# First stage without GpSimd, unnormalised exponentials stored, sums applied in the mixing, second values in a six-place ring

## What was changed

The second values, the scores of both batch elements and `Z` now live in one tile `big` of eight places of 16 rows: places 0 to 3 hold the scores of element 0, 4 to 7 those of element 1. Later places 0 to 5 are a ring for the second values and places 6 and 7 are `Z`, which so has two quarters and not four. GpSimd does nothing in the first stage. The softmax goes in 16 halves of a chunk, subtractions on VectorE alone, and the bare exponentials are stored, 128 partitions x 8 KB in one transfer. The inverse sums are turned and spread over partitions by TensorE into `norm`, and ScalarE applies them to the gathered result in the mixing, one head at a time. ScalarE in place of VectorE copies the `rv` chunks out of PSUM. The first two quarters of element 1's second values are loaded at the beginning of the mixing.

```diff
+YC = 16
+RV_SLOTS = 6
+def rv_slot(b, c):
+    return (b * (N // YC) + c) % RV_SLOTS
+def load_rv(eng, big, rv_d, b, c, done):
+    for half in range(2):
+        eng.dma_start(big[half * N:(half + 1) * N, rv_slot(b, c)], rv_d[b, :, c * YC:(c + 1) * YC, :]).then_inc(done, 16)
...
-    EXPS = {9: (0, 1), 10: (2, 3, 4), 11: (5, 6, 7)}
-    SUMS = {10: (0, 1), 11: (2, 3, 4), 12: (5, 6, 7)}
+    ORDER = (tuple(range(NC)), (4, 5, 6, 7, 0, 1, 2, 3))
+    PE_SUMS = (0, 5)
+    SUBS = {8: range(0, 6), 9: range(6, 13), 10: range(13, NHALF)}
+    EXPS = {9: range(0, 4), 10: range(4, 8), 11: range(8, 12), 12: range(12, NHALF)}
+    SUMS = {11: range(1, 8), 12: range(8, 12), 13: range(12, NHALF)}
+    STORES = {9: (0, 1), 10: (2, 3), 11: (4, 5), 12: (6, 7)}
...
# SyncE, first stage
+                    for k in STORES.get(j, ()):
+                        save(0, k)
+                    if j == max(SUMS):
+                        sp.wait_ge(att_out[0], 16 * NC)
+                        sp.wait_ge(dve_summed, NHALF - 1)
...
+                        for c in range(N // YC):
+                            load_rv(sp, big, rv_d, 0, c, rv_back)
+                for k in range(NC):
+                    save(1, k)
...
# TensorE, end of the first stage
+                norms(0)
...
+                norms(1)
...
# ScalarE, first stage
+                    exps = list(EXPS.get(j, ()))
+                    for k in exps[:3]:
+                        exponent(0, k)
+                    for g in range(2):
+                        act.wait_ge(rv_made, j * 2 + g + 1)
+                        reach(act, rv_out[j % 2], j // 2 * 16)
+                        nc.scalar.copy(rvs[:, j % 2, 2 * g:2 * g + 2, :], psP[:, g, :].rearrange("p (t d) -> p t d", t=2)).then_inc(rv_kept, 1)
+                        if g == 0:
+                            for k in exps[3:]:
+                                exponent(0, k)
...
# VectorE, end of the first stage
-                for c in DVE_SUBS[b]:
-                    nc.vector.tensor_tensor(part(b, c), part(b, c), over(top[:, b, :], AB), ALU.subtract).then_inc(dve_shifted, 1)
-                for c in DVE_SUMS[b]:
-                    add_up(b, c)
-                invert(b)
-                dve.wait_ge(inverted, B)
-                for c in DVE_MULS[b]:
-                    dve.wait_ge(exped, b * NC + c + 1)
-                    nc.vector.tensor_tensor(part(b, c), part(b, c), over(rden[:, b, :], AB), ALU.mult).then_inc(dve_normed, 1)
-            @block.gpsimd
-            def _(pool):
-                for b in range(B):
-                    pool.wait_ge(topped, b + 1)
-                    for c in POOL_SUBS[b]:
-                        nc.gpsimd.tensor_tensor(part(b, c), part(b, c), over(top[:, b, :], AB), ALU.subtract).then_inc(pool_shifted, 1)
-                    pool.wait_ge(inverted, b + 1)
-                    for c in POOL_MULS[b]:
-                        pool.wait_ge(exped, b * NC + c + 1)
-                        nc.gpsimd.tensor_tensor(part(b, c), part(b, c), over(rden[:, b, :], AB), ALU.mult).then_inc(pool_normed, 1)
+                for k in range(NHALF):
+                    subtract(1, k)
+                for k in range(2 * PE_SUMS[1] + 1, NHALF):
+                    add_up(1, k, 2 * PE_SUMS[1] + 1)
+                invert(1)
...
# mix_pairs
-        Z = mp.sb("Z", [P, NQ, YC, D])
+        Z = big[:, RV_SLOTS:RV_SLOTS + 2]
...
+                for c in (0, 1):
+                    load_rv(sp, big, rv_d, 1, c, rv_in[c])
...
+                for c in (2, 3):
+                    sp.wait_ge(z_dve, HEAD + (NH - 1) * NQ + c - 1)
+                    sp.wait_ge(z_pool, HEAD + (NH - 1) * NQ + c - 1)
+                    load_rv(sp, big, rv_d, 1, c, rv_in[c])
...
# TensorE, one pair
                     mix(n, s, 1)
-                    if not first:
-                        gather(n - 1, 1 - s)
                     if not last:
                         lv(n + 1, 1 - s)
+                    if not first:
+                        gather(n - 1, 1 - s, 0)
                     mix(n, s, 2)
+                    if not first:
+                        gather(n - 1, 1 - s, 1)
                     mix(n, s, 3)
...
# ScalarE, keep_o
-                    nc.scalar.copy(oS[:, s, :], psN[:, 0:D]).then_inc(o_kept, 1)
+                    for h in range(H):
+                        ins = nc.scalar.activation(oS[:, s, h * DK:(h + 1) * DK], psN[:, h * DK:(h + 1) * DK], ACT.Copy,
+                                                   scale=norm[:, n // NH, h // HG, h % HG, n % NH:n % NH + 1])
...
# VectorE and GpSimd, pair_products
-                        dve.wait_ge(z_used, HEAD + (n - 1) * NQ + c + 1)
+                        dve.wait_ge(z_used, HEAD + n * NQ + c - 1)
```

More of the change, by code:

```diff
@@ L158, in reach, with half, over @@
                 eng.wait_ge(sem, count)
[L160 to L177, removed]
+        def half(b, k):
+            r = ORDER[b][k // 2] * AB + k % 2 * (AB // 2)
+            return E[b][:, r:r + AB // 2, :]
+        def over(v):
+            return v.unsqueeze(1).broadcast_to([P, AB // 2, F])
         loads = [(ident[:, :], ident_d), (wrk[:, :, :], k_rows(w_rk)), (wrv[:, :, :], k_rows(w_rv)), (wlk[:, :, :], k_rows(w_lk)),
@@ L192, in load, with save @@
                         sp.dma_start(xl[c * N:(c + 1) * N, s], x[b, :, a].rearrange("x (t c) d -> c x t d", c=2)[c]).then_inc(xl_in[s], 16)
[L194 to L197, removed]
+                def save(b, k):
+                    sp.wait_ge(exped, b * NHALF + 2 * k + 2)
+                    c = ORDER[b][k]
+                    sp.dma_start(by_partition(att)[b, :, c * AB:(c + 1) * AB, :], E[b][:, c * AB:(c + 1) * AB, :]).then_inc(att_out[b], 16)
                 sp.dma_start(*loads[0]).then_inc(w_in, 16)
@@ L276, in _, with norms, exponent @@
                 pe.wait_ge(kept, NJ)
-                b = B - 1
-                for c in PE_SUMS[b]:
-                    pe.wait_ge(exped, b * NC + c + 1)
+                def norms(b):
+                    pe.wait_ge(inverted, b + 1)
+                    for h in range(HG):
+                        mm = pe.transpose(psT[0:N, 0, h * P:(h + 1) * P], rden[:, b, h * N:(h + 1) * N], ident[:, :])
+                    mm.then_inc(rden_turned, 1)
+                    pe.wait_ge(rdenT_kept, b + 1)
+                    pe.wait_ge(spread_made, 2)
+                    reach(pe, norm_kept, b)
+                    for c in range(2):
+                        mm = pe.matmul(psT[:, 1, 0:N * G * HG // 2], spread[:, c, :], rdenT[:, :, :].rearrange("y h (g n c) -> y c g h n", g=G, c=2)[:, c],
+                                       start=(c == 0), stop=(c == 1))
+                    mm.then_inc(norm_made, 1)
+                norms(0)
+                for k in range(PE_SUMS[1]):
+                    pe.wait_ge(exped, NHALF + 2 * k + 2)
+                    r = ORDER[1][k] * AB
                     for u in range(AB // 2):
-                        mm = pe.matmul(psS[:, 0, :], ident[:, :], E[b][:, c * AB + 2 * u:c * AB + 2 * u + 2, :].rearrange("p a f -> p (a f)"),
-                                       start=(c == PE_SUMS[b][0] and u == 0), stop=(c == PE_SUMS[b][-1] and u == AB // 2 - 1))
+                        mm = pe.matmul(psS[:, 0, :], ident[:, :], E[1][:, r + 2 * u:r + 2 * u + 2, :].rearrange("p a f -> p (a f)"),
+                                       start=(k == 0 and u == 0), stop=(k == PE_SUMS[1] - 1 and u == AB // 2 - 1))
                 mm.then_inc(pe_summed, 1)
+                norms(1)
             @block.scalar
             def _(act):
-                def exponent(b, c):
-                    wait_shifted(act, b, c)
-                    nc.scalar.activation(part(b, c), part(b, c), ACT.Exp, scale=float(DK) ** -0.5).then_inc(exped, 1)
+                def exponent(b, k):
+                    act.wait_ge(shifted, b * NHALF + k + 1)
+                    nc.scalar.activation(half(b, k), half(b, k), ACT.Exp, scale=float(DK) ** -0.5).then_inc(exped, 1)
                 def keep(j):
@@ L308, in _, with most @@
                 keep(NJ - 1)
-                for c in range(NC):
-                    exponent(B - 1, c)
+                keep_norms(0)
+                for k in range(NHALF):
+                    exponent(1, k)
+                keep_norms(1)
             @block.vector
             def _(dve):
-                def most(j, half):
+                def most(j, u):
                     b, i = j // NC, j % NC
-                    rows = [E[b][:, i * AB + 4 * u:i * AB + 4 * u + 4, :] for u in range(2)]
+                    rows = [E[b][:, i * AB + 4 * v:i * AB + 4 * v + 4, :] for v in range(2)]
+                    dve.wait_ge(kept, j + 1)
                     if i == 0:
-                        if half == 0:
-                            dve.wait_ge(kept, j + 1)
+                        if u == 0:
                             nc.vector.tensor_tensor(run[:, :, :], rows[0], rows[1], ALU.max).then_inc(maxed, 1)
                         return
```

(109 more changed lines are left out.)

114 lines of the change are left out of this document (55 added, 59 removed).

## The program it belongs to

```python
lk, rk, lv, rv = ((x @ W).reshape(b, n, n, H, DK) for W in (W_lk, W_rk, W_lv, W_rv))
scores = einsum('bxahd,bayhd->bxayh', lk, rk) / sqrt(DK)
att = softmax(scores, axis=2)                      # over a
o = einsum('bxayh,bxahd,bayhd->bxyhd', att, lv, rv)
# then a dense block with layer norms, full attention over 4096 tokens, and a recurrent layer
```

## The kernel as it stood

| what | us |
|---|---|
| median of 3 runs | 4137.0 (4132.11 to 4137.24) |
| the profiled execution's own time | 4140.06 |
| span of the profiled execution | 4138.3 |
| first product of the mixing begins | 383.5 |
| last product of the mixing begins | 1204.9 |
| VectorE busy between 1000 and 1050 | 49.15 |
| GpSimd busy between 1000 and 1050 | 50.00 |
| ScalarE busy between 1000 and 1050 | 38.42 |
| TensorE in a pair of the mixing: a quarter, the gather, the first values | 1.96, 1.96, 1.13 |
| DMA moved from 300 to 320, 320 to 340, 340 to 360 | 210, 164, 282 GB/s |
| a gather's result copied by ScalarE (128x256), mean | 0.394 (median) |

### One profiled run, no edit

One profiled execution on the slowest core, in us unless ns is written; L12 is line 12 of the kernel. 1 busy time (PEld: TensorE's weight loads), 2 busy tenths in 40 slices (PEclk: granted clock), 3 DMA queues, 4 the chain that ended last, 5 costly groups with the idle time before them and its releaser, 6 DMA issues. The chain is left out here.

```text
span 4138.3 us, 80479 instructions
## 1 busy us (share of the span) xinstructions
PE 3626.7 (88%) x29887; PEld 2981.7 (72%) x29887; DVE 2923.9 (71%) x4176; ACT 2330.6 (56%) x5708; POOL 1374.5 (33%) x730
## 2 busy tenths in 40 slices
PE   8873888688869997999999979999999787788897
PEld 5541666466648886888888878888888644688886
DVE  2657999799966774577777755777777644577787
ACT  2422777577754554566656655566666401477776
POOL 0355999799964552100000011000000000122254
PEclk9986999899989998999999999999999899999999
DMA  4355111411122333000000021000000133554565
GB/s 124 93 152 148 43 42 42 110 44 41 42 56 87 107 103 106 21 16 16 16 16 26 11 71 41 16 16 16 16 16 11 40 132 132 164 137 135 146 201 174
DMA packets 210637, 303.42 MB, mean 73 GB/s; under 512 B 18624, under 2 KB 156736, under 8 KB 209728
## 3 DMA queue, kind: packets, MB, share of 16 engines
q1 hardware_dynamic: 201152, 291.51, 23.6%
q10 hardware_dynamic: 9216, 8.39, 0.6%
HBM read 199.18 MB, written 100.66 MB: 72 GB/s over the span
## 5 line engine op out<-in xcount | busy, mean ns | idle before, releaser
L631 POOL TENSOR_TENSOR mp_Z<-mp_lvs,mx_rv 128x1280 f32<-128x1280 f32 (+1 forms) x256 | 796.1, 3615 | 63.1 <-ACT mp_lvs L554 38.5
L611 DVE TENSOR_TENSOR mp_Z<-mp_psL,mx_rv 128x2816 f32<-128x2816 f32 (+1 forms) x256 | 783.9, 3139 | 46.6 <-DMA mx_rv<-rv 25.1
L561 ACT ACTIVATE mp_cut<-mp_psO,mx_mask 128x128 f32<-128x128 f32 x2048 | 551.7, 406 | 155.1 <-PE mp_psO L504 155.1
L504 PE MATMUL mp_psO<-mp_Z,mp_pair 128*16 128x256 f32 x8192 | 502.7, 387 | 107.3 <-POOL mp_Z L631 94.9
L1198 PE MATMUL sv_psO<-at_v_hi,sv_p_hi 128*128 128x258 f32 x2048 | 583.2, 285 | 13.3 <-DVE sv_p_lo L1286 10.1
L1198 PE MATMUL sv_psO<-at_v_lo,sv_p_hi 128*128 128x258 f32 x2048 | 578.1, 282 | 0.0
L1198 PE MATMUL sv_psO<-at_v_hi,sv_p_lo 128*128 128x258 f32 x2048 | 577.6, 282 | 0.0
L504 PEld LDWEIGHTS mp_psO<-mp_Z,mp_pair 128*16 128x16 f32 x8192 | 338.5, 124 | 247.6 <-DVE mp_Z L611 136.0
L1217 ACT COPY sv_S<-sv_psS 128x512 f32<-128x512 f32 x512 | 300.8, 588 | 379.8 <-PE sv_psS L1172 265.7
L1261 DVE TENSOR_TENSOR sv_run<-sv_run,sv_S 128x512 f32<-128x512 f32 x448 | 314.5, 702 | 249.7 <-ACT sv_S L1217 249.1
L1286 DVE TENSOR_TENSOR sv_p_lo<-sv_S,sv_p_hi 128x512 fp32r<-128x512 f32 x512 | 354.0, 691 | 107.3 <-ACT sv_p_hi L1226 105.4
(11 more groups left out here) (221 smaller groups left out, 7080.0 us busy)
## 6 DMA issues: line engine op xcount, KB each, us to landing
re_xg<-xg SPq DMA_DIRECT2D x192, 384.0 KB, 3.3
xg<-ga_xg SPq DMA_DIRECT2D x32, 768.0 KB, 3.7
mp_pair<-att SPq DMA_DIRECT2D x128, 128.0 KB, 2.6
fr_xr<-in_x SPq DMA_DIRECT2D x16, 512.0 KB, 4.4
fr_xl<-in_x SPq DMA_DIRECT2D x32, 256.0 KB, 4.2
rv<-fr_rvs SPq DMA_DIRECT2D x16, 512.0 KB, 3.0
att<-mx_rv SPq DMA_DIRECT2D x16, 512.0 KB, 7.0
att<-fr_E SPq DMA_DIRECT2D x16, 512.0 KB, 6.6
```

The costliest lines, as they stand in the source:

```text
L504: mm = pe.matmul(psO[32 * j:32 * j + 2 * H, c % 2, q, :], pair[:, s, :, :, c * YC + y], Z[:, c, y, :], start=True, stop=True, tile_positio ...
L561: ins = nc.scalar.activation(cut[:, s, c, :, h * DK:(h + 1) * DK], psO[:, c % 2, :, h * DK:(h + 1) * DK], ACT.Copy, scale=mask[:, h:h + 1])
L611: nc.vector.tensor_tensor(Z[:, c, 0:m], psL[:, s, 0:D].unsqueeze(1).broadcast_to([P, m, D]), rv[:, c * YC:c * YC + m, :], ALU.mult).then_i ...
L631: nc.gpsimd.tensor_tensor(Z[:, c, m:YC], lvs[:, s, :].unsqueeze(1).broadcast_to([P, YC - m, D]), rv[:, c * YC + m:(c + 1) * YC, :], ALU.mu ...
```

## A guess before measuring

Score chunks were taken as bound by TensorE except beside GpSimd, the first stage's end by stores and hand-over. 4137 - 60 (first product earlier) - 22 (ring) + 10 (two-quarter Z) = 4065 us, between 4035 and 4105.

## Timing with the edit

The kernel now needs 1.7% less time.

The changed kernel takes 4065.5 us (median of 4 runs, 4062.6 to 4069.6) against 4137.1 (4132.1 to 4140.3): a ratio of 0.9829, with a 95% interval from 0.9812 to 0.9846. That is 71.6 us less.

The account below looks back on a forecast made before the run.

Parts of the forecast that it names:

- 22 - 10 = 12: Mixing: 22 us saved by the ring nearly hiding the reload, less 10 us for Z with two quarters.
- Score chunks: 15 to 20 us less, since VectorE is slowed by GpSimd: Score chunks: without GpSimd, a 3.96 us maximum takes 1.22; gain 15 to 20 us, last maximum near 275, not 293.
- After the maxima: 42 us less, bounded by the stores: Last maximum to first product: 90 us before; multiplications go, storing bounds the rest; first product near 322.
- the step on the bound: End of first stage: storing 8.4 MB at some 280 GB/s, 30 us, 35 with start and landing.
- the hand-over: Between the stores and the mixing's first product: 10 us.
- The load of second values beside the score chunks is free: Score chunks: second values are loaded during them, with no time charged for it.
- The reload hidden by the ring: 22 us less: Mixing: the reload that stopped VectorE for 25.1 us is nearly hidden by the ring, minus 22 us.
- The two-quarter Z costs 0.15 us a pair, and ScalarE's eight copies have room: Mixing: two-quarter Z adds 0.15 us in each of 64 pairs, plus 10; ScalarE's extra 1.1 us a pair fits.
- The wait that I had named: Mixing: a product must wait for TensorE two quarters back, 13.1 us against a period of 12.5.
- The strongest way to a slower kernel: Mixing: ring and scaled copies delay each pair by 1.5 us, 96 in all, time about 4151; slower 0.04.

## Looking back

### Why the prediction was right, and where its steps were not

The main cause: 70 of the 73.5 us come from the first stage. GpSimd no longer works beside VectorE there, the multiplications by the inverse sums are gone from its end, and loads and stores run beside the arithmetic. With the multiplications alone put back, and the stores waiting for them again, the stretch from element 1's maxima to the first product of the mixing grew from 47.4 to 67.3 us and the kernel took 4083.5 us. With GpSimd alone made busy on a tile that nothing waits for, the score chunks took 140.5 us, where four kernels without it took 125.7 to 127.8, and the kernel took 4080.6. These two runs account for some 33 to 35 of the 70 us, a net 7 to 10 more belong to the early load of the second values, as said below, and the rest is read from traces and not undone alone.

I forecast 4065 and 4065.5 was measured. The sum was closer than its terms, whose errors cancelled, and that was luck: the first stage gave 70 us where I had 60, the mixing 6.3 where I had 22 - 10 = 12, and the other stages took 2.7 us more.

**Score chunks: 15 to 20 us less, since VectorE is slowed by GpSimd.** The mechanism was right and the size too small: 25.8 us. TensorE waited 21.5 us for VectorE's copies before and not at all after: 15.1 us for the copies of `rk` and 6.4 for those of the `rv` chunks, which ScalarE now makes. GpSimd busy for nothing brought 12.2 us of the first wait back. With only element 0's subtractions on GpSimd it was 3.4 us, as VectorE then has less to do. A VectorE instruction of 1.22 us with both operands in SBUF lasted 3.96 us beside GpSimd in the kernel before, and up to 5.07 with GpSimd's subtractions put back. The Trainium skill, page "SBUF — State Buffer", section "SBUF: two separate sides", says that VectorE instructions with two SBUF inputs and GpSimd's instructions take "an exclusive lock, not a bandwidth split", held for the whole instruction. The trace agrees with that rule: 5.07 us is about the length of one 128x2048 instruction of GpSimd (4.5 to 5.5), and a copy out of PSUM kept its 0.68 to 0.69 us throughout.

Some 11 to 13 us of the 25.8 were not put back by a run. What may lie in them, and is not shown, are the copies of the `rv` chunks that moved to ScalarE; the length of GpSimd's instructions, a median of 5.0 us in the kernel before and 2.3 in the one with GpSimd busy for nothing; and TensorE's granted clock. That clock was 0.88 on average over these chunks before and 0.93 after, but also 0.92 with GpSimd busy for nothing, and no run separates its part.

**After the maxima: 42 us less, bounded by the stores.** The total was right, 43.3, and the step on the bound was wrong. I put the stores at 280 GB/s and 35 us with landing. That rate was the mean of a stretch of the kernel before, whose stores took 64 partitions in pieces of 1 KB. The new stores, of 128 partitions in pieces of 8 KB, moved at 419 GB/s, took some 20 us and had nearly ended at 291. VectorE's chain of subtractions, sums and inverse ran from 266.7 to 295.3, with the spreading of the sums to 299.5, and then the hand-over took 14 us and not 10. The first product came at 313.6, where I had put it at 322. It is the missing multiplications that made room for this: put back, they held the first store until 31.5 us after the maxima, where it had been 3.9, the stores ended the stage in place of VectorE's chain, and it was 19.9 us longer.

I had also not seen that splitting work with GpSimd had cost time: both engines together needed 24.1 us for element 1's subtractions, and VectorE alone needs 18.3.

**The load of second values beside the score chunks is free.** The prediction charged nothing for it, and that term was wrong. With the load put after the chunks, the stage's end grew by 19.6 us, but the chunks were 10.1 to 12.2 us shorter and the kernel took 4073.6 us. That is a net gain from the early load of 7 to 10 us by the stretches, 8 by the medians and 12 by the ratios, whose intervals just touch. The price shows as a stop of TensorE of 7.9 us beside the load, after 105 of 128 score products. The kernel before had one of 4.3 us after the same 105 products, beside its stores, and with the load moved away the 128 products ran through. The profile names no semaphore as the end of either stop. After it the granted clock was 0.63 between 245 and 250, so the work that followed was slower too. A second stop, ahead of the last of 128 score products in the middle of the stage, grew from 2.0 us before to 5.3 in the changed kernel and in all six of its variants. DMA moved 285 GB/s beside it in the changed kernel and 179 before. The prediction had no term for it either. By the Trainium skill, page "Runtime: NRT & Kernel Launch", section "Instruction fetch mechanics", an engine fetches its instructions through a DMA queue of its own in blocks of 256. A stop at the same place in both kernels, which vanishes where DMA is nearly idle (28 GB/s from 220 to 240 with the load moved away), agrees with this. But no run isolates the fetch, and the size does not follow the traffic alone: the stop of 4.3 us stood beside 257 GB/s and that of 7.9 beside 209.

**The reload hidden by the ring: 22 us less.** With the ring undone, and Z at four quarters with it, the mixing took 17.2 us more, so the direction held and the size was too large. The ring moved the wait. The 128 KB of x for the second pair of element 1 were issued behind 4.2 MB of second values, TensorE waited 10.4 us for them, and VectorE 10.6 us behind it. With that x issued first the stop was 5.7 us, for the last quarter of second values.

**The two-quarter Z costs 0.15 us a pair, and ScalarE's eight copies have room.** The size was near, 0.12 us, and the cause was the wrong one. The wait that I had named is there: VectorE's products wait for TensorE to be done with a quarter, 5.0 us in 20 pairs. But with four quarters of Z another wait came in its place and the period stayed at 12.54 us, while with one plain copy in place of eight scaled ones (and the sums left unapplied) it fell from 12.55 to 12.44, with the two-quarter Z and TensorE's new order kept. ScalarE is busy for 41.8 of 50 us and so seemed free, but TensorE waits for what stands behind the copies in ScalarE's order. With four quarters, this shows: TensorE stood 1.7 us in each pair for ScalarE's cutting of heads, which had waited behind the copies. By which wait the copies lengthen the pair of the changed kernel itself, its trace does not show.

The strongest way to a slower kernel, a delay of 1.5 us in each pair, did not come near: it was 0.12.

### What to carry to other kernels

Before work is shared between VectorE and GpSimd, look at whether VectorE's instructions read two operands from SBUF. If they do, measure VectorE alone: here it was quicker without help, 18.3 against 24.1 us. A factor that is constant over a sum belongs after the sum, where it touches the small result. Its cost may have been that of what waited for it: here the stores could start 28 us earlier. Place the small operations that are left on an engine whose order holds nothing up. And whenever a large transfer is moved to an earlier place, look at what small loads and what instructions then queue behind it.

### What the runs showed of the hardware that was not expected

- The stores of 128 partitions x 8 KB moved at 419 to 431 GB/s with a DMA share of 1.0, and the loads of second values, of 64 partitions x 16 KB each, at 213 GB/s with the same share. The direction, the number of partitions and the layout differ between them, and no run separates these.
- GpSimd's instruction length counts, and not only its being busy: beside its instructions of 128x2048 a 1.22 us instruction of VectorE reached 5.07 us, and beside those of 128x768 (49.78 / 21 = 2.37 us each in the first burst) it took 1.88 to 2.49.
- GpSimd was slowed as well. In the kernel before, where both subtracted, VectorE's 128x2048 took 6.6 us each, and 2.3 once GpSimd was done; GpSimd's took 6.6, and 4.5 at the least beside other work of VectorE.
- In the mixing, VectorE reads one operand from PSUM, and it and GpSimd are both busy for over 48 of 50 us with VectorE's 128x2816 product at 3.18 us, 1.13 ns an element. That is no more than the 1.22 us for 1024 elements, 1.19 ns, that a two-operand instruction in SBUF needs without GpSimd.
